# Side work and its PSUM banks placed anew, and the passes over the units written out, in a two-layer vision tower

## What was changed

Nearly every entry of AT, on all five engines, gets another sub, and BANK gives most side matmuls another of the three banks. The operations themselves, their sizes and their waits stay. In `run_units` the loop goes, and all passes are written out one behind the other, with waits against constants. In the table below the entries of ScalarE and VectorE are left out; they move by similar amounts (on ScalarE "soft" from -26 to -20, "BC" from -31 to -16; on VectorE "soft" from -25 to -16, "res400" from 185 to 192).

```diff
 AT = {
-    "SP": {"img": -82, "crep6": 223, "crep7": 224, "store": 242, "cw": 159, "crep0": 167, "crep1": 167,
-           "crep2": 169, "crep3": 171, "crep4": 178, "rows": -12, "crep5": 183},
-    "PE": {"mul5": 193, "actT0": 99, "actT1": 102, "actT2": 104, "outproj0": 106, "outproj1": 106, "up6": 204,
-           "mul6": 206, "x1T0": 111, "x1T1": 113, "ffn0": 115, "embed0": -76, "ffn1": 118, "up7": 216,
-           "embed1": -70, "mul7": 220, "xnT0": 126, "up8": 222, "xnT1": 126, "w_in0": 128, "mul8": 226,
-           "w_in1": 130, "w_in2": 131, "down10": 228, "down11": 228, "xda": 134, "xdb": 135, "down12": 234,
-           "down13": 234, "x0T0": -54, "x0T1": -53, "w_out1": 139, "zt0": -50, "zt1": -50, "xz0": -48,
-           "w_out0": 145, "w_outs0": 145, "w_outs1": 147, "zt2": -45, "xz1": -42, "zt3": -41, "xz2": -39,
-           "x3T0": 153, "x3T1": 154, "gate": 156, "BCa": -35, "up0": 158, "delta0a": -33, "BCb": -32,
-           "delta0b": -32, "delta1a": -30, "delta1b": -30, "delta2a": -29, "delta2b": -29, "cwT": 163,
-           "mul0": 165, "up1": 166, "mul1": 168, "up2": 168, "mul2": 169, "up3": 170, "mul3": 172, "up4": 174,
-           "duT0": -16, "mul4": 177, "up5": 179, "BT": -11, "down00": 183, "down01": 184, "duT1": -7,
-           "duT2": -5, "down02": 189, "down03": 191},
...
-    "POOL": {"rstd0": 108, "norm1": 109, "mul5": 215, "rstd1": 121, "prenorm": 123, "rstd_pre": -66, "mul6": 223,
-           "norm0": -64, "mul7": 224, "norm2": 136, "rstd4": 234, "bias": 141, "norm4": 244, "rstd3": 150,
-           "norm3": 152, "mul0": 168, "soft0": -23, "mul1": 170, "soft1": -20, "mul2": 175, "mul3": 179,
-           "mul4": 180, "soft2": -12},
+    "SP": {"img": -85, "crep6": 210, "crep7": 213, "store": 247, "cw": 164, "crep0": 165, "crep1": 168,
+           "crep2": 168, "crep3": 175, "rows": -13, "crep4": 181, "crep5": 182},
+    "PE": {"down03": 192, "mul5": 194, "actT0": 99, "actT1": 101, "actT2": 104, "outproj0": 106,
+           "outproj1": 108, "up6": 205, "embed0": -81, "mul6": 208, "x1T0": 114, "x1T1": 115, "embed1": -75,
+           "ffn0": 118, "ffn1": 120, "up7": 218, "mul7": 220, "up8": 221, "xnT0": 126, "xnT1": 128,
+           "w_in0": 130, "w_in1": 131, "w_in2": 133, "xda": 134, "mul8": 231, "xdb": 138, "down10": 235,
+           "down11": 237, "x0T0": -51, "down12": 238, "x0T1": -50, "down13": 238, "zt0": -49, "xz0": -49,
+           "zt1": -47, "w_out1": 148, "w_out0": 150, "w_outs0": 150, "w_outs1": 152, "xz1": -40, "zt2": -39,
+           "xz2": -38, "zt3": -36, "x3T0": 157, "delta0a": -35, "x3T1": 157, "gate": 158, "delta0b": -31,
+           "delta1a": -31, "delta1b": -30, "up0": 162, "delta2a": -29, "delta2b": -29, "cwT": 163, "mul0": 164,
+           "up1": 166, "mul1": 167, "up2": 169, "mul2": 170, "up3": 172, "BCa": -18, "BCb": -17, "mul3": 175,
+           "up4": 177, "BT": -14, "mul4": 180, "duT0": -11, "up5": 182, "down00": 184, "down01": 185,
+           "duT1": -6, "duT2": -5, "down02": 189},
...
+    "POOL": {"mul5": 204, "rstd0": 110, "norm1": 111, "mul6": 210, "rstd1": 123, "prenorm": 125, "rstd_pre": -66,
+           "mul7": 224, "norm0": -61, "norm2": 134, "bias": 138, "rstd4": 236, "norm4": 241, "rstd3": 153,
+           "norm3": 153, "mul0": 166, "mul1": 168, "mul2": 173, "soft0": -16, "mul3": 177, "soft1": -12,
+           "mul4": 180, "soft2": -8},
 }
-BANK = {"actT0": 2, "actT1": 1, "actT2": 2, "outproj0": 0, "outproj1": 2, "x1T0": 0, "x1T1": 0, "ffn0": 1,
-        "ffn1": 2, "xnT0": 2, "xnT1": 2, "w_in0": 2, "w_in1": 0, "w_in2": 2, "xd": 0, "w_out0": 1,
-        "w_out1": 2, "x3T0": 0, "x3T1": 0, "gate": 0, "cwT": 1, "embed0": 0, "embed1": 2, "x0T0": 1,
-        "x0T1": 0, "xz0": 0, "zt0": 0, "zt1": 1, "xz1": 2, "zt2": 1, "xz2": 1, "zt3": 1, "delta0": 2,
-        "delta1": 1, "delta2": 2, "BT": 1, "BC": 0, "duT0": 2, "duT1": 2, "duT2": 1, "up0": 2, "mul0": 0,
-        "up1": 2, "mul1": 0, "up2": 1, "mul2": 2, "up3": 0, "mul3": 2, "up4": 1, "mul4": 0, "down00": 2,
-        "down01": 1, "up5": 0, "mul5": 1, "up6": 0, "mul6": 2, "up7": 0, "mul7": 1, "up8": 0, "mul8": 1,
+BANK = {"actT0": 0, "actT1": 0, "actT2": 0, "outproj0": 1, "outproj1": 0, "x1T0": 1, "x1T1": 0, "ffn0": 2,
+        "ffn1": 2, "xnT0": 2, "xnT1": 0, "w_in0": 0, "w_in1": 1, "w_in2": 2, "xd": 0, "w_out0": 1,
+        "w_out1": 0, "x3T0": 2, "x3T1": 0, "gate": 0, "cwT": 0, "embed0": 0, "embed1": 1, "x0T0": 2,
+        "x0T1": 1, "xz0": 2, "zt0": 0, "zt1": 1, "xz1": 2, "zt2": 0, "xz2": 1, "zt3": 0, "delta0": 2,
+        "delta1": 1, "delta2": 1, "BT": 0, "BC": 0, "duT0": 2, "duT1": 0, "duT2": 0, "up0": 2, "mul0": 0,
+        "up1": 1, "mul1": 0, "up2": 1, "mul2": 0, "up3": 2, "mul3": 1, "up4": 2, "mul4": 1, "down00": 1,
+        "down01": 0, "up5": 2, "mul5": 1, "up6": 2, "mul6": 1, "up7": 2, "mul7": 0, "up8": 1, "mul8": 1,
         "down10": 1, "down11": 0}
 PLAN = {e: [[(name, a // SUBS) for name, a in at.items() if a % SUBS == j] for j in range(SUBS)] for e, at in AT.items()}
 
@@ -118,7 +118,7 @@
 
     def __init__(self, n, parity):
         self.n, self.parity = n, parity
-        self.has_previous = not isinstance(n, int) or n > 0
+        self.has_previous = n > 0
 
     def nth(self, per_unit, k):
 
@@ -324,18 +324,11 @@
 
             def one(n, parity):
                 def role(behind):
-                    there = not isinstance(n, int) or 0 <= n - behind < units
+                    there = 0 <= n - behind < units
                     return Unit(n - behind, (parity + behind) % 2) if there else None
                 body(role)
 
-            one(-1, 1)
-            for n in range(min(units, 4)):
-                one(n, n % 2)
-            if units > 6:
-                with eng.Fori(2, units // 2 - 1) as j:
-                    one(j * 2, 0)
-                    one(j * 2 + 1, 1)
-            for n in range(max(4, units - 2), units + 2):
+            for n in range(-1, units + 2):
                 one(n, n % 2)
 
         def run_sides(plan, steps, role, j):
@@ -865,7 +858,7 @@
             def embed(i):
                 def step(W):
                     act.wait_ge(*embed_pe.of(W, i + 1))
-                    if not isinstance(W.n, int) or W.n > 1:
+                    if W.n > 1:
                         act.wait_ge(*res_dve.of(W, 2 - 2 * res_dve.per_unit))
                     f(h0[:, W.parity, 2 * i:2 * i + 2, :], two(BANK[f"embed{i}"]), ACT.Copy).then_inc(embed_act.sem, 1)
                 return step
@@ -1191,7 +1184,7 @@
 
             def zt(k):
                 def step(W):
-                    if k == 0 and (not isinstance(W.n, int) or W.n > 1):
+                    if k == 0 and (W.n > 1):
                         dve.wait_ge(*act_tp.of(W, -CI))
                     dve.wait_ge(*thz_act.of(W, k + 1))
                     v.scalar_tensor_tensor(gz[:, W.parity, k, :], thz[:, k % 2, 0:DI], 1.0, T[BANK[f"zt{k}"]][:, 0:DI],
```

## What the kernel has to compute

```python
def reference(x, ...):
    h = _L0_tok_ref(x, ...)                  # 64 x 256 tokens x 192
    h = _layernorm(h + _L0_attn_ref(h, ...)) # Mamba: d_inner 384, 32 states, 7 taps
    h = _layernorm(h + _L0_ffn_ref(h, ...))  # x @ sign(w).T
    h = _layernorm(h + _L1_attn_ref(h, ...)) # 384 channels, 4 taps, 16 states
    h = _layernorm(h + _L1_ffn_ref(h, ...))  # 8 experts, top 2 in the top 2 groups
    return h

# inside _L0_attn_ref
    dA = jnp.exp(delta[..., None] * A)
    dBx = (delta * xc)[..., None] * Bm[:, :, None, :]
    def step(h, inp):
        dA_t, dBx_t, C_t = inp
        h = dA_t * h + dBx_t
        y = jnp.einsum('bdn,bn->bd', h, C_t)
        return (h, y)

# inside _L1_ffn_ref
    h = jax.nn.silu(h1) * h3
    y = jnp.einsum('tei,edi,te->td', h, w2, cw)
    z = jax.nn.silu(x2 @ sw1.T) * (x2 @ sw3.T) @ sw2.T
```

## Where the time went without the edit

| | |
|---|---|
| median of 3 runs | 6980.59 us (6967.11 to 6990.21) |
| profiled execution | 6987.1 us, span 6985.1 us, mean granted clock 0.963 |
| instructions | 121043 |
| TensorE busy (matmul) | 6221.1 us, 89% |
| TensorE busy (weight load) | 4758.8 us, 68% |
| VectorE busy | 5909.3 us, 85% |
| ScalarE busy | 5549.4 us, 79% |
| GpSimd busy | 5013.7 us, 72% |
| chain that ended last | PE 37%, issue 22%, DVE 18%, POOL 14%, ACT 5%, DMA 3% |
| instruction queues | 5.59 MB and 2.84 MB, 0.3% and 0.1% of the DMA engines |

### Its profile

How to read it: one execution, slowest core, us unless ns; L and a number is a source line. 1 busy time by engine, 2 the same in 40 slices (tenths; PEclk the granted TensorE clock), 3 DMA queues, 4 the chain that set the end, 5 groups by cost and what they waited for, 6 DMA issues and landing times.

```text
span 6985.1 us, 121043 instructions
## 1 busy us (share of the span) xinstructions
PE 6221.1 (89%) x37468; PEld 4758.8 (68%) x37468; DVE 5909.3 (85%) x7927; ACT 5549.4 (79%) x9861; POOL 5013.7 (72%) x2790
## 2 busy tenths in 40 slices
PE   5899999988899988899989999889999889999986
PEld 3676677766677766677666777666777666777664
DVE  4888988888888888888888888889888888888883
ACT  4888888878888878888788888788888778888871
POOL 3777777767687767687777777677777676877772
PEclk8999999999999999999999999999999999999997
DMA  2111111111111111111111111111111111111110
GB/s 63 49 50 54 47 53 53 60 50 55 44 60 53 58 52 52 47 57 56 54 51 50 49 57 57 52 55 47 54 53 60 51 52 47 57 56 57 53 51 20
DMA packets 131441, 366.10 MB, mean 52 GB/s; under 512 B 14017, under 2 KB 30817, under 8 KB 130529
## 3 DMA queue, kind: packets, MB, share of 16 engines
q1 hardware_dynamic: 130656, 357.47, 15.8%
q0 software_dynamic: 96, 0.20, 0.0%
HBM read 342.22 MB, written 15.40 MB: 51 GB/s over the span
## 4 chain that ended last, share of the span: by engine, by line
PE 37%; issue 22%; DVE 18%; POOL 14%; ACT 5%; DMA 3%; DVEq 0%; POOLq 0%; SPq 0%; ACTq 0%
PE D L676 9%; PE y L691 9%; POOL h L1376 9%; DVE h L1227 6%; PE T L561 5%; PE T L444 4%; POOL hid L1346 3%; PE T L599 2%; DVE T L1041 2%; PE T L549 2%; DVE T L1180 2%; POOL delta L1352 2%; ACT sT L938 1%; DMA crep<-cw_dram 1%; ACT decay L927 1%
## 5 line engine op out<-in xcount | busy, mean ns | idle before, releaser
L1376 POOL TENSOR_TENSOR h<-h,c_rep 128x1024 f32<-128x1024 f32 x1536 | 3662.9, 2395 | 1522.5 <-DVE h L1227 1478.3
L1227 DVE TENSOR_TENSOR_SCAN h<-decay,D 128x512 f32<-128x512 f32 x3072 | 3628.8, 1209 | 620.5 <-PE D L676 542.4
L927 ACT ACTIVATE decay<-delta,w 128x510 f32<-128x510 f32 x3072 | 2192.5, 714 | 484.4 <-DVE h L1227 476.7
L938 ACT ACTIVATE sT<-duT,Bt 128x384 f32<-128x384 f32 x4096 | 2374.4, 604 | 52.5 <-PE D L676 52.1
L676 PE MATMUL D<-w,sT 128*128 128x128 f32 x12288 | 1914.5, 279 | 310.8 <-DVE h L1227 190.9
L691 PE MATMUL y<-w,h 128*128 128x128 f32 x12288 | 1906.3, 278 | 21.2 <-POOL h L1376 21.2
L691 PEld LDWEIGHTS y<-w,h 128*128 128x128 f32 x12288 | 1493.8, 144 | 567.6 <-issue 492.4
L676 PEld LDWEIGHTS D<-w,sT 128*128 128x128 f32 x12288 | 1456.7, 144 | 391.1 <-DVE h L1227 223.8
L561 PE MATMUL T<-xeT,w 96*128 96x512 f32 x2304 | 1093.6, 600 | 1.4 <-DVE hid L1163 0.8
L561 PEld LDWEIGHTS T<-xeT,w 96*128 96x128 f32 x2304 | 402.8, 193 | 311.9 <-issue 308.2
L1180 DVE SCALAR_TENSOR_TENSOR T<-convin,w,T 128x512 f32<-128x512 f32 x576 | 430.0, 746 | 15.5 <-ACT T L842 5.1
(11 more groups left out here) (174 smaller groups left out, 6464.1 us busy)
## 6 DMA issues: line engine op xcount, KB each, us to landing
c_rep<-c_dram SPq DMA_DIRECT2D x512, 512.0 KB, 3.7
crep<-cw_dram SPq DMA_DIRECT2D x256, 256.0 KB, 3.6
result<-xe SPq DMA_DIRECT2D x32, 384.0 KB, 2.8
w<-in_p SPq DMA_DIRECT2D x1, 2745.0 KB, 22.5
w<-in_p SPq DMA_DIRECT2D x1, 2711.5 KB, 10.4
c_dram<-rows SPq DMA_DIRECT2D x32, 64.0 KB, 3.0
tokc<-tok_dram SPq DMA_DIRECT2D x64, 3.0 KB
h<-in_fold SPq DMA_DIRECT2D x1, 672.0 KB, 23.7
```

Of the source, the lines that this page charges most:

```text
L927: f(halves(decay[:, a % NA, :])[:, :, 1:], halves(delta[:, U.parity, c, :])[:, :, 1:], ACT.Exp, scale=a_neg[:, c, n:n + 1]).then_inc(decay ...
L938: last = f(sT[:, n % NS, k, :], duT[:, U.parity, k, :], ACT.Copy, scale=Bt[:, U.parity, k, n:n + 1])
L1227: v.tensor_tensor_scan(h[:, b % NX, s, :], decay[:, a % NA, :], D[a % ND][:, :], 0.0, ALU.mult, ALU.add).then_inc(scanned.sem, 1)
L1376: g_.tensor_tensor(h[:, b % NX], h[:, b % NX], row, ALU.mult).then_inc(weighted.sem, 1)
```

## A guess before measuring

The prediction took hand-overs between engines, not any single engine, to bound the kernel. It summed 6981 - 38 (loop turns) - 30 (GpSimd's waits for weights) = 6913 us, with a range from 6825 to 6990 us.

## On the chip

The kernel now needs 5.0% less time.

The changed kernel takes 6629.74 us (median of 4, 6627.19 to 6630.88), against 6975.05 us before: ratio 0.9502, 95% interval 0.9484 to 0.9520. The forecast was 6913 us, with a range down to 6825 us. The direction was right; the gain is 345 us where 68 us were forecast.

A forecast was written before the change was run, and what follows sets the result against it.

The forecast's parts named there:

- Step 1: Whole kernel: no single engine bounds it; TensorE busy 89%, VectorE 85%, the loss is in hand-overs inside the 96-sub beat.
- Step 2: Ends of loop rounds: engines start anew, "issue" of 2.71 and 3.17 us; thirteen rounds at about 2.9 us make 38 us.
- side sum from the windows: Scan windows of 200 us: 93 scans written out, 91 in the loop; up to 110 us over 26 passes, not counted.
- Step 3: Instruction fetch: instruction bytes stay about the same with passes written out, as the loop's are fetched too.
- Step 4: GpSimd's multiplies of experts 3, 4 and 6, 7, moved apart: about 60 of 82.8 us wait goes, half counted, 30 us.
- Step 5: All other moved entries of the tables: taken as neutral, with no gain or loss.
- The strongest way to slower: Softplus to transposed input, less room: one sub late each pass adds 70 us, about 7013 us; slower by over 0.3%: 0.14.

## Review

### Why the prediction was wrong in size

**The main cause.** The kernel became 345 us faster mostly because small VectorE operations no longer wait for GpSimd inside their own rows. An operation that reads two operands from SBUF, and begins while an operation of GpSimd runs (mostly its multiply of 2.4 us), does not run until that is over: six such operations a pass took 1.5 to 2.8 us in place of 0.2 to 0.7 us, 334 us in all, and 45 us after the change. With the small operations of the states and the router replaced by reductions with one input of the same size, nothing moved, the written-out kernel with the old tables fell from 6908 to 6547 us, and the one with the new tables stayed at 6627 us. So the whole gain of the new tables over the old (278 us, both written out) is what they do about this waiting; in all else they are 81 us worse.

**By parts.** With only the loop written out the kernel took 6908 us, 71 us less than before; with only the new tables 6755 us, 225 us less. Together it is 345 us: with the new tables the loop's cost is 125 us. It isn't TensorE's clock: with only the new tables it was granted at 0.963, as before.

**Step 1, nothing but hand-overs bounds the kernel: incomplete.** The prediction took VectorE's 85% for work. 334 us of it were waiting, about 10 us in each pass. The rows were there to be read in the kernel before: a 128x32 operation of 2310 ns mean beside others of the same shape at 0.2 us. The Trainium skill's page "SBUF — State Buffer", section "Who interferes with whom", says that a VectorE instruction with two SBUF inputs contends with a GpSimd instruction that reads SBUF, and that the later one to issue blocks until the other is over. The trace agrees, both ways: where GpSimd was first, VectorE's 0.192 us became 2.38 us and ended with GpSimd's operation; where VectorE was first, GpSimd's 2.37 us became 3.80 us. GpSimd's side of it fell from 58 to 2 us with the change; no run removed it alone.

**Step 2, the turns of the loop cost 38 us: the term was too small, by what it left out.** At a turn the mechanism was right: in the kernel with the new tables and the loop, VectorE's next scan came 2.6 us late for "issue", TensorE's weights 2.8 us late. By the sub-to-sub times averaged over passes 8 to 27, the turn costs 2.4 us a round with the old tables, 29 us for the twelve turns taken, near the 38 us. Forgotten was the rest, some 3.7 us a round, 13 rounds: 3.4 us of it fall into the subs of the states' and the router's steps, which are chains of small dependent operations, each with its wait. The loop's waits against registers need 16,500 more instructions; that these are what delays the chains is likely, not shown. The two make up the 71 us, roughly. With the new tables the turn and the two subs behind it cost 8.4 us. The Trainium skill's page "Runtime: NRT & Kernel Launch", section "Instruction fetch mechanics", says that a taken branch to code outside the present window stalls until that code is fetched. The trace agrees in the place: at the twelve taken turns of the kernel before, TensorE's branch took 3.3 to 5.2 us, and 0.08 us the last time, when it was not taken; on the other engines it never took over 0.07 us. No run here shows the fetch itself. The prediction's side sum from the windows, up to 110 us, should read 118 us (2.198 less 2.151 us a sub, times 96 subs and 26 passes); it was not used.

**Step 3, instruction bytes stay about the same and don't matter: right in effect, not in size.** The two instruction queues moved 4.95 and 1.74 MB after, 5.59 and 2.84 MB before, a fifth less. With 26 passes written out, "issue" fell from 22% to 4% of the chain.

**Step 4, GpSimd's waits for the experts' rows of weights (in the buffer crep) are worth 30 us: the wait fell as said, its worth is not shown.** It went from 82.8 to 19.8 us. But the kernel with the old tables and one-input operations keeps 78.3 us of it and is the fastest of all, so that wait was not what held the kernel; GpSimd's wait for the experts' products rose from 11.9 to 123.1 us in the changed kernel instead.

**Step 5, the rest of the re-placement is neutral: the step that failed.** The prediction put it at nothing, without a row for it. The new tables are worth 225 us with the loop kept and 278 us with it written out, where the prediction had 30 us, and what they do is take away the hidden waits. Moving only the router's three steps on VectorE by one sub, from an odd one (where GpSimd is just released) to an even one, took the kernel from 6908 to 6808 us.

**The strongest way to slower,** the shorter room from softplus to the transposed input, did not make the kernel slower; passes 4 to 28 went from 211.6 to 199.8 us.

**What stays open.** The price of a hidden wait depends on what stands beside it. Waits added to the changed kernel went with 257 us for 238 us of extra busy time; the router's were worth 100 us for 111; removing all from the old tables was worth 362 us for 315; removing the last 45 us from the new tables was worth 3. TensorE's clock moved in all of these but the last: it was granted at 0.954 against 0.965 where waits were added, at 0.976 against 0.965 where the router's went, and at 0.979 against 0.965 where all went, with 107 us more, 40 us less and 82 us less of TensorE's busy time. So the price per us of wait is known only together with the clock. Some 7 us of the 362 are shorter operations. When the states' steps were moved to empty their waits under the old banks, the gain was lost to bank waits (216 and 238 us at TensorE), so why the new tables are worse by 81 us apart from the waits (at granted clocks of 0.973 and 0.979), and which of their banks were needed to make room, isn't settled.

### What to carry to other kernels

Before trusting a busy share, compare each operation's mean with the shortest row of the same shape, above all small VectorE operations beside long GpSimd ones. When one semaphore releases GpSimd and the next VectorE operation reads two SBUF operands, the two meet in every pass: put such work where GpSimd is idle or waiting for VectorE anyway (shown here), or give it one operand in PSUM (such operations never waited in these rows, but none was changed over to it here). And when steps are moved, look at who holds the PSUM bank behind them, since some 5.9 us of hidden waits emptied in each pass were here mostly paid back by a wait of 7.4 us for a bank.

### What the runs showed of the hardware

- Which VectorE operations waited for GpSimd: tensor_tensor, scalar_tensor_tensor and tensor_tensor_scan with both inputs in SBUF (0.19 to 2.38 us, 0.42 to 2.41 us, 0.68 to 2.79 us), and a tensor_scalar in SBUF (0.18 to 1.44 us). Which did not, though they ran beside it: the scans and the tensor_tensor with one input in PSUM, reciprocal, tensor_reduce, bn_stats. The row of the main scan in the kernel before, 3072 of them with GpSimd busy 72% of the time, spreads by 0.04 us only:

```profile
L1227 DVE TENSOR_TENSOR_SCAN h<-decay,D x3072: 1185/1212/1223, 116.3 to 6809.3; 128x512 f32<-128x512 f32 x192
```

- GpSimd waited for VectorE in the same way: its multiply of 2.37 us took 3.80 us where VectorE's 128x1536 operation on two SBUF operands (softplus) had begun 0.16 us before it.
- The profile counts such a wait as busy time of the waiting operation, so it is in no list of waits.
- TensorE's taken branch at the end of a loop round took 3.3 to 5.2 us, VectorE's 0.063 us.
- Hardware loops were not free: 13 rounds cost 71 us with the old tables and 125 us with the new ones.
